# Layer 0's FFN in f32r parts, with the parts made inside the loop that builds its weights

**Profiler page.** The page is one execution under the profiler, slowest core; times in us unless marked ns, Lnnn a source line. Parts: engine busy times, 40 slices in busy tenths (PEclk is TensorE's granted clock), DMA queues, the critical chain, the costliest instruction groups (busy, mean ns, idle before and its releaser), DMA issues.

```text
span 1244.0 us, 22501 instructions
## 1 busy us (share of the span) xinstructions
PE 1060.4 (85%) x7798; PEld 735.8 (59%) x7798; DVE 562.3 (45%) x1259; ACT 252.8 (20%) x684; POOL 309.5 (25%) x261
## 2 busy tenths in 40 slices
PE   0005999899889888959999999979999789999998
PEld 0003556565556565634444444479999668677776
DVE  5984887788878887830001122252220012321211
ACT  3194222221222122210000000042221440100000
POOL 6832444343334343313332333310000000000000
PEclk9998999989999999979999999989999998999999
DMA  5123455655555655346554343172411540332221
GB/s 120 55 88 102 140 166 165 169 170 153 145 169 162 168 173 154 107 157 180 151 148 124 111 111 111 51 167 65 45 13 67 197 157 1 97 114 93 97 93 51
DMA packets 181046, 149.53 MB, mean 120 GB/s; under 512 B 117021, under 2 KB 145181, under 8 KB 180872
## 3 DMA queue, kind: packets, MB, share of 16 engines
q1 hardware_dynamic: 167672, 121.57, 35.4%
q0 software_dynamic: 7472, 26.88, 6.3%
q10 hardware_dynamic: 5856, 0.44, 0.3%
HBM read 117.27 MB, written 33.68 MB: 121 GB/s over the span
## 4 chain that ended last, share of the span: by engine, by line
PE 74%; DVE 8%; issue 6%; ACT 5%; DMA 5%; ACTq 1%; DVEq 0%; SPq 0%; POOLq 0%; POOL 0%
PE ps L1002 26%; PE ps L972 19%; PE ps L878 12%; PE ps L894 8%; DMA sorted_rows<-act,slot 4%; PE ps L1039 2%; PE ps L1095 2%; DVE ps L1274 2%; PE ps L958 1%; ACT w L662 1%; ACT w L669 1%; PE ps L887 1%; DVE w L1165 1%; DVE w L1163 1%; PE ps L1027 1%
## 5 line engine op out<-in xcount | busy, mean ns | idle before, releaser
L878 PEld LDWEIGHTS ps<-ruv,act 128*128 128x128 bf16 x3072 | 191.1, 101 | 143.3 <-ACT w L685 78.2
L878 PE MATMUL ps<-ruv,act 128*128 128x136 bf16 x3072 | 221.5, 228 | 40.8 <-ACT w L685 40.8
L1274 DVE COPY_PREDICATED ps<-w,ps 128x384 f32<-128x384 uint8 (+7 forms) x768 | 211.3, 325 | 71.9 <-PE ps L878 63.4
L972 PE MATMUL ps<-w,act 128*128 x544 | 238.3, 596 | 0.9 <-ACT act L727 0.8
L1002 PE MATMUL ps<-mt,xs 128*128 128x512 f32 x768 | 185.8, 401 | 0.0
L559 POOL TENSOR_TENSOR ruv<-w,cst 128x408 bf16<-128x408 bf16 x128 | 119.5, 957 | 243.4 <-PE ps L878 177.6
L972 PEld LDWEIGHTS ps<-w,act 128*128 128x128 f32 x544 | 102.6, 191 | 123.9 <-issue 123.9
L1002 PEld LDWEIGHTS ps<-mt,xs 128*128 128x128 f32 x768 | 145.8, 190 | 36.9 <-issue 7.4
L894 PE MATMUL ps<-ruv,w 128*32 128x512 f32 (+3 forms) x1536 | 155.4, 499 | 11.0 <-DMA ruv<-k_pad 8.6
L1002 PE MATMUL ps<-w2t,xs 128*128 128x356 f32 (+1 forms) x864 | 141.5, 326 | 3.3 <-DVE w2t L1371 3.3
L1002 PEld LDWEIGHTS ps<-w2t,xs 128*128 128x128 f32 x864 | 141.2, 189 | 3.5 <-issue 3.5
(11 more groups left out here) (200 smaller groups left out, 822.8 us busy)
## 6 DMA issues: line engine op xcount, KB each, us to landing
ruv<-k_pad SPq DMA_DIRECT2D x128, 256.0 KB, 4.0
act<-code_lo SPq DMA_DIRECT2D x128, 128.0 KB
act<-x_rows SPq DMA_DIRECT2D x32, 512.0 KB, 4.2
ruv<-sorted_rows SPq DMA_DIRECT2D x17, 520.0 KB, 3.5
w<-in_x SPq DMA_DIRECT2D x64, 128.0 KB, 5.0
out_rows<-act SPq DMA_DIRECT2D x16, 512.0 KB, 2.9
w<-in_L_ffn_W SPq DMA_DIRECT2D x8, 512.0 KB, 4.8
w<-in_L_cond_W SPq DMA_DIRECT2D x8, 512.0 KB, 5.0
```

Of the source, the lines that this page charges most:

```text
L878: mm = pe.matmul(ps[:, 2 + 2 * j + g, at:at + A17 * 8], oh[pr % 2][:, g, k * P:k * P + P], lb[pr % 2][:, g, part].rearrange("p o a -> p (o ...
L972: mm = pe.matmul(ps[:, bank, :], y_t[j % 2][:, k], w01[:, bass.ds(kind * (KC * L) + (L * k + TC * half), TC)], start=(k == 0), stop=(k == ...
L1274: ve.copy_predicated(rows[:, :, :, 0:w], m.unsqueeze(3).broadcast_to([P, 2, 8 * (end - first), w]), rows[:, :, :, w:2 * w]).then_inc(mux[s ...
```

**Timings so far.**

| | before |
|---|---|
| time, median of 3 runs | 1248.01 us (1246.0 to 1252.4) |
| the profiled execution's own time | 1246.09 us |
| its span | 1244.0 us |
| TensorE, busy | 1060.4 us (85%) |
| VectorE, busy | 562.3 us (45%) |
| Pool, busy | 309.5 us (25%) |
| ScalarE, busy | 252.8 us (20%) |

**Computes.**

```python
y = causal_conv(x * mask_in, k) * mask_in       # by a kernel k of each of the 64 rows h, 1024 long
high = norm(y) > 64                             # of each of the 2048 rows of y
w_l, w_h = lut4[codes & 15], lut8[codes]        # 1024 x 1024 each, by table look-up
x = x + where(high, y @ w_h.T, y @ w_l.T) + bias
# layer 1: x = x + ffn(lora(x)), whose two 1024 x 1024 weights are multiplied first
```

**Change tried.** The FFN's weight and y are each split into a high part (rounded to f32r) and a low part (the rest), and each matmul becomes three. ScalarE makes the high part of a quad's weight columns in the next quad after take 4, and Pool the low part after its second operand. ScalarE's squares move behind take 11. The convolution's eight blocks are issued in five groups a quad where there were nine. Pool's scatter moves ahead of its last operand. In the FFN VectorE makes y's low parts; the bias sums that it made beside the FFN go to the stage of the weights' product, with their own loads. Some buffers move.

```diff
 # Pool
+            def low_parts(q):
+                pl.wait_ge(w_hi_done, q + 1)
+                pl.tensor_tensor(w_lo_cols[at], w_cols[at], w_hi_cols[at].bitcast(F32), ALU.subtract
+                                 ).then_inc(w_lo_done, 1)
...
                 for pr in range(NPAIR):
+                    if pr == 3 and not first:
+                        scatter(q - 1)
                     pl.wait_ge(unit_done, q * 12 + 3 * pr + 3)
...
                     ins.then_inc(lb_done, 1)
-                    if pr == 3 and not first:
-                        scatter(q - 1)
+                    if pr == 1 and not first:
+                        low_parts(q - 1)
 # ScalarE
+            def high_parts(q):
+                ac.wait_ge(mux_free, q * 12 + 15)
+                ac.activation(w_hi_cols[at], w_cols[at], ACT.Copy).then_inc(w_hi_done, 1)
-                for u in range(9):
+                for u in range(10):
                     take(q, u)
-                take(q, 9)
-                ac.wait_ge(ys_done, q + 2)
-                ac.activation(junk, ys, ACT.Square, accum_out=ssq[:, bass.ds(q, 1)]).then_inc(sq_done, 1)
+                    if u == 4 and not first:
+                        high_parts(q - 1)
                 if not last:
                     masked_rows(q + 1)
                 take(q, 10)
                 take(q, 11)
+                ac.wait_ge(ys_done, q + 2)
+                ac.activation(junk, ys, ACT.Square, accum_out=ssq[:, bass.ds(q, 1)]).then_inc(sq_done, 1)
 # TensorE: which convolution blocks (bank, j) follow unit u
-            after = {0: ((1, 0),), 1: ((1, 1),), 2: ((1, 2),), 3: ((1, 3),), 4: ((1, 4),), 5: ((1, 5),),
-                     6: ((1, 6), (1, 7)), 7: ((0, 0),), 8: ((0, 1), (0, 2), (0, 3))}
+            after = {1: ((1, 0), (1, 1)), 3: ((1, 2), (1, 3)), 5: ((1, 4), (1, 5)), 6: ((1, 6), (1, 7)),
+                     8: ((0, 0), (0, 1), (0, 2), (0, 3))}
...
-                        mm = pe.matmul(ps[:, bank, :], y_t[j % 2][:, k],
-                                       w01[:, bass.ds(kind * (KC * L) + (L * k + TC * half), TC)],
-                                       start=(k == 0), stop=(k == KC - 1))
+                        for part, (y, w) in enumerate(((y_hi, w_hi), (y_hi, w_lo), (y_lo, w_hi))):
+                            mm = pe.matmul(ps[:, bank, :], y[j % 2][:, k],
+                                           w[:, bass.ds(kind * (KC * L) + (L * k + TC * half), TC)],
+                                           start=(k == 0 and part == 0), stop=(k == KC - 1 and part == 2))
 # VectorE
-                    if u == 1 and not first:
+                    if u == 2 and not first:
                         slots(q - 1)
...
+            def y_low(j):
+                for b in range(2):
+                    ve.tensor_tensor(y_lo[j % 2][at], ps[:, 4 + b].rearrange("p (k t) -> p k t", k=4),
+                                     y_hi[j % 2][at].bitcast(F32), ALU.subtract).then_inc(ylo_done, 1)
...
-                if j >= NB - KC:
...
-                    ve.tensor_tensor(junk2, w2_raw[n], b1_row, ALU.mult).then_inc(junk_made, 1)
-                    ve.wait_ge(junk_made, n + 1)
-                    ve.tensor_reduce(biasc[:, n:n + 1], junk2, AX.X, ALU.add).then_inc(bias_done, 1)
...
                 weight_lo(i + 3)
+                bias_sum(i)
```

More of the change, by code:

```diff
@@ L137, in build_kernel @@
         r3, u, v = ruv[:, 0:4 * L], ruv[:, 4 * L:6 * L], ruv[:, 6 * L:7 * L]
+        with ExitStack() as second:
+            w_hi = second.enter_context(nc.sbuf_tensor("w_hi", [P, 2 * KC * L], F32R))
+            y_split = second.enter_context(nc.sbuf_tensor("y_split", [P, 4 * L], F32R))
+            second.enter_context(nc.sbuf_tensor("ruv_kept", [P, 7 * L], F32))
+            w_lo = second.enter_context(nc.sbuf_tensor("w_lo", [P, 2 * KC * L], F32R))
         w2t = sb("w2t", [P, 2 * KC * MW], F32R)
@@ L160, in build_kernel @@
         xm = w2b[:, 2048:3072]
-        ys = act[:, :, :].rearrange("p k t -> p (k t)")[:, 0:L]
+        ys = ruv[:, 5632:5632 + L]
         code_t = w2b[:, 4096:6144].bitcast(I32).rearrange("p (k o) -> p k o", k=KC)
@@ L176, in build_kernel @@
                for i in range(2)]
-        srow = act_f[:, 0:ROW]
-        fill = act_f[:, 2560:2560 + ROW]
+        srow = ruv[:, 5632:5632 + ROW]
+        fill = r3[:, 0:ROW]
+        w_cols = w01[:, :].rearrange("p (s o) -> p s o", o=L)
+        w_hi_cols = w_hi[:, :].rearrange("p (s o) -> p s o", o=L)
+        w_lo_cols = w_lo[:, :].rearrange("p (s o) -> p s o", o=L)
         sc = w2b[:, 7888:7888 + S_END]
@@ L209, in build_kernel @@
         x1_new = [ruv[:, 2 * ROW + L * (2 + i):2 * ROW + L * (3 + i)] for i in range(2)]
-        y_t = [act_f[:, 17024 + L * i:17024 + L * i + L].rearrange("p (k t) -> p k t", k=KC) for i in range(2)]
-        bias_row = act_f[:, 17024 + 2 * L:17024 + 3 * L].rearrange("p (k l) -> p k l", k=KC)
+        y_hi = [y_split[:, L * i:L * i + L].rearrange("p (k t) -> p k t", k=KC) for i in range(2)]
+        y_lo = [y_split[:, L * i + 2 * L:L * i + 3 * L].rearrange("p (k t) -> p k t", k=KC) for i in range(2)]
+        bias_row = w2[:, 0:L].rearrange("p (k l) -> p k l", k=KC)
         lmask = act_f[:, 20096:20096 + P]
@@ L214, in build_kernel @@
         gb_t = act_f[R1_:2 * R1_, KC * T:KC * T + NT * GC].rearrange("p (t g) -> p t g", g=GC)
-        b1_row, junk2 = act_f[:, 0:L], act_f[:, L:2 * L]
-        w2_raw = [w2[:, L * n:L * n + L] for n in range(KC)]
+        w2_raw = [w2[:, L * n + L:L * n + 2 * L] for n in range(KC - 1)] + [ruv[:, 0:L]]
         w2t_hi = w2t[:, 0:KC * MW].rearrange("p (k o) -> p k o", k=KC)
@@ L221, in build_kernel @@
         raw = [w2[:, L * i:L * i + L].rearrange("p (k r) -> p k r", k=KC) for i in range(3)]
-        x_hi = [xs[:, 2 * L * i:2 * L * i + L].rearrange("p (k r) -> p k r", k=KC) for i in range(3)]
-        x_lo = [xs[:, 2 * L * i + L:2 * L * i + 2 * L].rearrange("p (k r) -> p k r", k=KC) for i in range(3)]
+        x_hi = [xs[:, 2 * L * i:2 * L * i + L].rearrange("p (k r) -> p k r", k=KC) for i in (1, 2, 0)]
+        x_lo = [xs[:, 2 * L * i + L:2 * L * i + 2 * L].rearrange("p (k r) -> p k r", k=KC) for i in (1, 2, 0)]
         mt_hi = mt[:, 0:KC * L].rearrange("p (k o) -> p k o", k=KC)
@@ L268, in build_kernel @@
         bias_row_in = sem("bias_row_in"); y_rows_in = [sem("y_rows_in0"), sem("y_rows_in1")]
-        yt_full = sem("yt_full"); yt_done = sem("yt_done"); tok_kept = sem("tok_kept")
+        yt_full = sem("yt_full"); yt_done = sem("yt_done"); ylo_done = sem("ylo_done"); w_hi_done = sem("w_hi_done"); w_lo_done = sem("w_lo_done"); b_rows_in = [sem("b_rows_in0"), sem("b_rows_in1")]; tok_kept = sem("tok_kept")
         x_rows_in = [sem("x_rows_in0"), sem("x_rows_in1")]; biased = sem("biased")
@@ L375, in _ @@
                          ).then_inc(bias_row_in, 16)
-            sp.dma_start(lmask, a["cst"][:, C_LORA:C_LORA + P]).then_inc(lmask_in, 16)
             sp.wait_ge(scattered, 16 * NB)
@@ L392, in _ @@
                     sp.wait_ge(mux[3], 12 * NQ + 1)
-                    sp.dma_start(b1_row, a["L1_cond_b"].partition_broadcast(P)).then_inc(b1_in, 16)
-                if 1 <= j <= KC:
+                if 1 <= j < KC:
                     sp.dma_start(w2_raw[j - 1], a["L1_ffn_W"][P * (j - 1):P * j, :]).then_inc(w2_in, 16)
@@ L402, in _ @@
             lora_b = a["L1_cond_lora_B"].rearrange("n (k p) r -> n p k r", p=P)
+            sp.wait_ge(yt_full, 2 * NB)
+            sp.dma_start(w2_raw[KC - 1], a["L1_ffn_W"][P * (KC - 1):P * KC, :]).then_inc(w2_in, 16)
             w1_tiles = a["L1_cond_W"].rearrange("(k p) (i c) -> i p k c", p=P, c=P)
@@ L406, in weight_tile @@
             def weight_tile(i):
-                if i < 3:
-                    sp.wait_ge(w2_full, 2 * i + 2)
-                    sp.wait_ge(bias_done, KC)
+                if i == 0:
+                    sp.wait_ge(biased, NB)
+                elif i < 3:
+                    sp.wait_ge(w2_full, 2 * i)
                 else:
@@ L446, in residual, with bias_tile @@
                 sp.dma_start(rows[t % 3], x1_tiles[t]).then_inc(rows_in[t % 3], 16)
+            def bias_tile(n):
+                if n >= 2:
+                    sp.wait_ge(junk_made, n - 1)
+                sp.dma_start(rows[n % 2], a["L1_ffn_W"][P * n:P * n + P, :]).then_inc(b_rows_in[n % 2], 16)
             for i in range(3):
                 weight_tile(i)
+            sp.dma_start(lmask, a["cst"][:, C_LORA:C_LORA + P]).then_inc(lmask_in, 16)
+            sp.dma_start(rows[2], a["L1_cond_b"].partition_broadcast(P)).then_inc(b1_in, 16)
+            for n in range(2):
+                bias_tile(n)
             sp.wait_ge(zw_made, 2)
@@ L453, in _ @@
                 lora_in(v)
-            sp.wait_ge(yt_done, 2 * NB)
-            sp.wait_ge(l0_full, 2 * NB)
-            sp.wait_ge(biased, NB)
+            for i in range(3, NW):
+                weight_tile(i)
+                if i - 1 < KC:
+                    bias_tile(i - 1)
```

(102 more changed lines are left out.)

**Estimate beforehand.** TensorE was taken to bound layer 0's FFN, and TensorE and VectorE to share the quad loop's path. 1248 - 37 - 2 + 48 = 1257 us, stated as 1256, range 1229 to 1279 with 8 chances in 10.

**Effect.** Run time went up by 3.1%.

| | before | after |
|---|---|---|
| time, median | 1247.01 us (4 runs) | 1286.23 us (1282.97 to 1286.61, 4 runs) |
| span of the profiled execution | 1244.0 us | 1281.2 us |
| TensorE, busy | 1060.4 us | 1016.2 us (79%) |
| VectorE, busy | 562.3 us | 567.7 us (44%) |

The change made the kernel slower: the ratio is 1.0311, with a 95% interval of 1.0277 to 1.0345. TensorE has 44 us less work, and the kernel takes 39 us longer.

What follows compares the result with a forecast made beforehand.

Steps and rivals of the forecast that it cites:

- The FFN in f32r parts: Layer 0's FFN, bound by TensorE: three f32r matmuls (726 ns) replace one fp32 (876 ns), 272 times; 37 us less.
- The bias sums: End of the FFN: the bias sums leave it, some 2 us more saved.
- The chain up to unit 6: Quad loop: take 4, high parts, low parts, third operand in sequence start unit 6 4.7 us later a quad.
- What is made good: Quad loop: little of the 4.7 us is recovered, leaving 3.2 us a quad, 48 us over 15 quads.
- The scatter moved forward gives nothing: Quad loop: scattering earlier gains nothing, because Pool already waited 2.04 us for the slot.
- The strongest way to the other side: Quad loop: new wait mostly replaces VectorE's idle nearly 5 us; at 1 us a quad, about 1224 us; faster 0.22.
- The two large terms, -37 and +48: Layer 0's FFN 37 us less by f32r parts; quad loop 48 us more by the chain over 15 quads.

**Why the prediction had the direction right and the size too small.**

The main cause of the slowdown is a wait that the change made between three engines. Each quad (64 columns of the weights) is looked up in 12 units on TensorE, and unit 6 needs Pool's third operand. Pool made the low parts ahead of that operand, these waited for ScalarE's high parts, and those stood behind take 4, the storing of unit 4. Take 4 comes after unit 5, since VectorE finishes a unit only after it has begun the next. TensorE stood idle for 5.60 us in a quad, and a quad grew from 26.70 to 32.40 us. With the high parts moved behind take 0, and nothing else, a quad took 25.84 us and the kernel 1186.51 us instead of 1286.23 us.

- **The FFN in f32r parts: right, mis-sized.** I forecast 37 us less, from 876 ns for an fp32 matmul and 242 ns for an f32r one, with some 4 us taken off because VectorE's low parts of y might not hide. The stage lost 47.3 us. They do hide: TensorE waited 1.5 us for them in all. Back to back the two matmuls took 858 and 227 ns, so three f32r ones for one fp32 saved 177 ns where I had 150.
- **The bias sums: right, mis-sized.** I forecast 2 us; the stretch between the FFN and the weights' product lost 3.9 us, and the rest of the kernel, where the sums went, is no longer than before.
- **The chain up to unit 6: right.** I put the delay of unit 6 at 4.7 us: take 4 some 1.4 us earlier than before, then 1.06 us for the high parts, 2.16 for the low parts, 1.73 for the operand and 0.3 for semaphores. Before, unit 6 started 18.51 us after VectorE's mask of the last convolution (432.76 to 451.27); after, 23.71 us (429.98 to 453.69). That is 5.2 us.
- **What is made good: wrong, and the step that failed.** I let the 4.7 us shrink to 3.2 us a quad, because the wait for the scatter's landing goes and fewer changes between convolution and units save some. Savings are there: the mask of the convolution no longer waits for the scatter, going back to nine groups cost 21 us with the chain in place and 20 us with the low parts behind the fourth operand, and with the high parts behind take 0 a quad was 0.86 us shorter than before. But the stall took them back. TensorE had stood idle for 5.60 us, its granted clock was 0.50 behind that, and unit 6 took 2.22 us instead of 1.24; in the quad from 429.98 to 462.84 us units 7 and 8 together took 2.74 us where they took 1.24 and 0.89. I had left the clock out. From unit 6 to the next mask it took 8.48 us before. In the changed kernel it took 9.15 us in that quad and 8.2 to 8.3 us in the shorter quads that alternate with its kind; with the high parts behind take 0 it took 7.69 us. So a quad lost 5.7 us, not 3.2, which is 85 us over 15 quads, not 48; the whole stretch up to the FFN grew by 88.5 us.
- **The price of the chain alone.** Against the kernel with the high parts behind take 0 it is 6.6 us a quad (32.40 against 25.84). By the traces 5.7 us of that is the later start of unit 6 (23.71 us after the mask against 18.04), and about 1 us the slower work behind the stall. That last share is an estimate from the stretches above; no run changed the clock alone.
- **The scatter moved forward gives nothing: right, as far as the traces show.** With the high parts behind take 0 Pool still waited 49.0 us in all for the slot ahead of its scatters.
- **The strongest way to the other side**, that the new wait would mostly replace old idle time of VectorE, did not happen: VectorE's predicated copies waited 63.4 us for the units before, and 177.7 us after.

The two large terms, -37 and +48, were both too small, by 10 and by 40 us. Luck hid part of the second error behind the first, and the sum came 30 us short of the measured 1286 us.

The Trainium skill, "TensorE: Matmul & The Clock Gate", section "HAM oscillation — how this bites in real kernels", describes this pattern: a wait long enough lets the clock drop, so the work behind every wait starts slow, each time. The trace agrees: the granted clock was 0.50 and 0.51 in the two stretches of 3 us behind the stall of that quad and 1.00 in the next, and unit 6 took 2.2 us in each of the 15 quads with the chain.

**What to carry to other kernels.**

When work is added on an engine that is mostly idle, look at what that work waits for, and not only at how long it is: what the program puts behind it on that engine inherits the wait. Here Pool was busy a quarter of the span, and an instruction of 1.06 us on ScalarE, placed four takes late, cost 100 us. With that one instruction moved, the change is worth having: 1186.51 us against 1245.84 us before. And when a stall is added to TensorE's path, look at the granted clock behind it and price the slower work as well as the stall.

**What the runs showed of the hardware that was not expected.**

VectorE's one-hot of 128x2048 from uint8 to bf16 was held by Pool's operations on two tensors in SBUF, when they began before it. Alone it takes 1.28 us in the changed kernel. When it began during Pool's multiplication (L552 before, L578 with the high parts behind take 0) it ended 1.08 to 1.10 us after Pool did, in every quad from 200 to 480 us of the two traces. The same holds for Pool's operands, save where the last of them had under 0.2 us left. In the kernel before:

```profile
455.43 2.16 POOL L552 TENSOR_TENSOR w<-w 128x1024 f32<-128x1024 f32 x1
...
457.32 1.36 DVE L1308 TENSOR_SCALAR act<-act,cst 128x2048 bf16<-128x2048 uint8 x1
```

Pool ends at 457.59, the one-hot at 458.68. With the high parts behind take 0:

```profile
447.09 2.14 POOL L578 TENSOR_TENSOR w<-w 128x1024 f32<-128x1024 f32 x1
...
447.89 2.44 DVE L1352 TENSOR_SCALAR act<-act,cst 128x2048 bf16<-128x2048 uint8 x1
```

These end at 449.23 and 450.33. The other order holds up Pool: in the same kernel a one-hot of 1.28 us began at 462.33, and the low parts, begun at 462.68, took 3.15 us, where they took 2.34 us in the changed kernel. With the low parts behind the fourth operand, Pool's first operation ended at 459.68, its second at 461.77, and the one-hot, of 4.62 us, at 462.86: it was still held while the second ran, though it had begun at 458.24. Over the loop the one-hot's mean was 1670 ns in the kernel before, 1454 ns in the changed kernel, 1706 ns with the high parts behind take 0, and 2353 ns with the low parts behind the fourth operand. Over 62 of them the last two differ by 40 us, of the 45.6 us between those two kernels' times (1186.51 and 1232.08 us). That these 40 us explain the difference is read from the traces; no run took the overlap away by itself.

The Trainium skill, "SBUF — State Buffer", section "Who interferes with whom", has this as an exclusive lock: a VectorE instruction in a two-port mode and a GpSimd instruction block each other whole, and the first to issue goes first. The traces agree on the blocking, in both orders; which mode the one-hot ran in they do not show. By order of issue alone the one-hot would have gone ahead of Pool's second operation, and there it did not. Once, in the kernel before, it did: begun at 250.89 during the third of four operands in a row, it ended at 252.68, and the fourth operand took 1.86 us instead of 0.87. What decides between them stays open.
